# Splitting each group's maximum into three bf16 parts: on VectorE behind the join, where GpSimd did it

## The chip, the cores and the metric

One Trainium2 chip, all 8 cores running the same program on their own share of the data. The time is device microseconds of the slowest core, the median over runs. Within a core, TensorE, VectorE, ScalarE and GpSimd work through their own instruction streams and wait for one another through semaphores.

## What is computed

A transformer layer on x of shape (2, 1024, 128), fp32: layer norm, causal attention with 16 heads of 8 columns, an FP8 dense product beside it, and the residual sum.

```
xn = layernorm(x)
score = Q K^T / sqrt(8) + causal mask;  score = score - max(score, axis=-1)
p = exp(score) / sum(exp(score));       attention = (p V) WO
dense = fp8(xn / s_in) @ fp8(W / s_k) * (s_in * s_k) + bias
x = x + attention + dense
```

The maximum over a row's keys is subtracted before the exponential. To have this done by the matmuls that make the scores, the kernel takes the maxima first, in a pass of its own over the scores.

## The kernel before

Each core holds one batch's 1024 keys and a quarter of its queries (256, in 8 strips of 32). The 16 heads are worked in 4 groups of 4. Q and K are split into three bf16 parts each, whose products stand side by side in the 64 rows of an operand, so that bf16 matmuls give scores of nearly fp32 accuracy.

For each group g (0 to 3) the work is:

- **Units "A" (g, 0) to (g, 8)**: TensorE computes plain scores into one of three PSUM banks (`max_scores`, L782, and masks, L788), and VectorE reduces each bank to the negated maxima of its strips (`take_max`, L579; L576 for the last unit, which has two equal pieces). When a unit is reduced VectorE raises `bank_free`. TensorE may write unit u only when unit u-3 has been reduced (`wait_bank`). Units 5 and 7 take two reductions each.
- **The join** (`join_max`, L584): when the ninth unit of the group is reduced, VectorE joins two half maxima per strip into `neg_max` (128x8 fp32) and raises `max_joined`.
- **The split** (`split_max`, on GpSimd, L374 to L381): waits for `max_joined`, casts the value to bf16 (part 0), subtracts (rest in fp32, and part 1 in bf16), subtracts again (part 2), with a drain after each dependent step, and raises `max_ready`. The three parts add up to the fp32 maximum.
- **The fill "M" g** (`fill_queries_and_max`): TensorE spreads the parts of Q (L695), then waits for `max_ready`, and adds the parts of the maximum with 32 small matmuls (L727). ScalarE copies the result to `qm` (L463); for groups 0 and 3 VectorE copies the second pair of heads (L565) and raises `half_taken`.
- **Scores "S"**, TensorE (L815, mask L821), exponentials on ScalarE (L476), **values "P"** on TensorE (L836), the heads turned out (**"T"**, L797) and divided by their sums on VectorE (L589, L592).

The order of all this is one hand-written list, `ORDER`, which TensorE, VectorE and ScalarE all follow, each taking the entries that are its own. Around the joins it reads (A counts on by nine to a group; M0 is the fill of group 0, V the values' projection, Q and K fills of operands, D the dense product):

```
... K01 A A A K11 V A A Q3 M0 A A Q2 S A A S V A A S S P A
A P M1 A A A S P S A A P P S A S A S P P A A M2 A S A A S P S A A P P S S T P P M3 S P S D S P T P S
```

The three A after K01 are units 0 to 2 of group 1; two more follow V, then M0. The first two A of group 2 follow the second V, and the next two stand apart around "S S P". Group 3 begins with the A before and after the S that follows "A A P P S".

VectorE: behind the join of a group its queue goes on with the reductions of the next group's units (after the last join, with the first heads turned out). Between its reductions in group 0 it also cuts the queries (L555).

GpSimd: after setup it quantises the dense weights; then it copies the core's own part of x (L388), splits the maxima of group 0, does the large half of quantising x (`quantise_big`, L343 to L355), splits group 1, does the small half (`quantise_small`, L360 to L370), splits groups 2 and 3, and adds the bias to the dense product (L397). The dense product, TensorE's L847, needs the quantised x.

Of the kernel before, what the change touches and what calls it, by code (L numbers as in the profile page):

```python
# [9 lines left out]
ALU = mybir.AluOpType  # L10
# [14 lines left out]
NG = H // J  # L25
# [120 lines left out]
def layer_kernel(nc, xk, xq, wq, wk, wv, wo, wf, s_in, s_k, bias, consts_in, out):  # L146
    ctx = ExitStack()
    with ctx:
        def sb(name, shape, dt):
            return ctx.enter_context(nc.sbuf_tensor(name, shape, dt))  # L150

        def sem(name):
            return ctx.enter_context(nc.semaphore(name))
# [29 lines left out]
        neg_max = sb("neg_max", [128, NG, NS], fp32)  # L183
        max_rest = sb("max_rest", [128, NG, NS], fp32)
        max_parts = sb("max_parts", [128, NG, NS, NP], bf16)
# [68 lines left out]
        bank_ready = sem("bank_ready")  # L254
        bank_free = sem("bank_free")
        max_joined = sem("max_joined")
        max_ready = sem("max_ready")
        v_ready = sem("v_ready")
        v_copied = sem("v_copied")
# [61 lines left out]
        def _(pool):  # L321
# [19 lines left out]
            def quantise_big(src, n):  # L341
                w = src.shape[1]
                pool.tensor_scalar(f_a[:, 0:w], src, half_inverse[:, n:n + 1], FP8_TOP, ALU.mult, ALU.min)  # L343
                pool.drain()
                pool.tensor_scalar(f_a[:, 0:w], f_a[:, 0:w], -FP8_TOP, None, ALU.max)
                pool.drain()
                pool.tensor_copy(f8_big[:, 0:w], f_a[:, 0:w], saturate=False)
                pool.drain()
                pool.tensor_copy(f_c[:, 0:w], f8_big[:, 0:w])
                pool.drain()  # L350
                pool.tensor_scalar(f_b[:, 0:w], f_c[:, 0:w], -0.5, 0.5, ALU.max, ALU.min)
                pool.drain()
                pool.tensor_tensor(f_c[:, 0:w], f_c[:, 0:w], f_b[:, 0:w], ALU.subtract)
                pool.drain()
                pool.tensor_scalar(f_c[:, 0:w], f_c[:, 0:w], 2.0, None, ALU.mult)  # L355
                pool.drain()

            def quantise_small(src, dst, n):
                w = src.shape[1]
                pool.tensor_scalar(f_a[:, 0:w], src, inverse[:, n:n + 1], 1.0, ALU.mult, ALU.min)  # L360
                pool.drain()
                pool.tensor_scalar(f_a[:, 0:w], f_a[:, 0:w], -1.0, None, ALU.max)
                pool.drain()
                pool.tensor_copy(f8_small[:, 0:w], f_a[:, 0:w], saturate=False)
                pool.drain()
                pool.tensor_tensor(f_c[:, 0:w], f_c[:, 0:w], f8_small[:, 0:w], ALU.add)
                pool.drain()
                pool.tensor_scalar(f_a[:, 0:w], f_c[:, 0:w], OVERFLOW, 0.0, ALU.mult, ALU.mult)
                pool.drain()
                return pool.tensor_tensor(dst, f_c[:, 0:w], f_a[:, 0:w], ALU.add)  # L370

            def split_max(g):

                pool.wait_ge(max_joined, g + 1)  # L374
                minus = neg_max[:, g, :]
                pool.tensor_copy(max_parts[:, g, :, 0], minus)  # L376
                pool.drain()
                pool.tensor_tensor(max_rest[:, g, :], minus, max_parts[:, g, :, 0], ALU.subtract)
                pool.tensor_tensor(max_parts[:, g, :, 1], minus, max_parts[:, g, :, 0], ALU.subtract)
                pool.drain()  # L380
                pool.tensor_tensor(max_parts[:, g, :, 2], max_rest[:, g, :], max_parts[:, g, :, 1], ALU.subtract).then_inc(max_ready, 1)  # L381

            pool.wait_ge(f_loaded, 64)
            pool.wait_ge(factors_ready, 3)
            quantise_big(wf_sb[:], 1)
# [1 line left out]
            pool.wait_ge(xnT_ready, 2)  # L387
            pool.tensor_copy(f_x[:].rearrange("p (t k) -> p t k", t=KT), xnT_own)  # L388
            pool.drain()
            split_max(0)  # L390
            quantise_big(f_x[:], 0)
            split_max(1)
            quantise_small(f_x[:], x_fp8[:], 0).then_inc(x_quantised, 1)
            for g in range(2, NG):
                split_max(g)
            pool.wait_ge(bank_free, UNIT_AT["dense", 0] + 1)
            pool.tensor_tensor(dense_bias[:], dense[:], bias_sb[:].unsqueeze(1).broadcast_to([128, QT, D]),  # L397
                               ALU.add).then_inc(bias_added, 1)
# [94 lines left out]
        def _(dve):  # L493
# [88 lines left out]
            def join_max(g):  # L582
                dve.wait_ge(bank_free, UNIT_AT["A", g, NA - 1] + 1)
                dve.tensor_tensor(neg_max[:, g, :], part_max[:, g, 0, :], part_max[:, g, 1, :], ALU.min).then_inc(max_joined, 1)  # L584

            def finish_heads(g, u):
                bank = ps_a[:, u % A_RING, :]
# [11 lines left out]
            for op in PLAN:  # L599
                if op[0] == "A":  # L600
                    g, i = op[1:]
# [14 lines left out]
                elif op[0] == "turn out":  # L616
                    g = op[1]
# [279 lines left out]
def build_program(inputs):  # L897
    nc = bass.Bass("TRN2", target_bir_lowering=False)
    aps = []
    for name, a in inputs.items():  # L900
        aps.append(nc.dram_tensor(name, a.shape, mybir.dt.from_np(a.dtype), kind="ExternalInput").ap())
    out = nc.dram_tensor("out", (SQ, D), fp32, kind="ExternalOutput").ap()
    layer_kernel(nc, *aps, out)
    return nc
# [52 lines left out]
```

## Time and profile before

| | us |
|---|---|
| median of 3 runs | 66.16 (66.14 to 66.81) |
| the profiled execution | 66.32 |
| its span on the slowest core (core 5) | 64.7 |
| spans of the 8 cores | 62.8 to 64.7 |

| engine | busy us | share of the span | instructions |
|---|---|---|---|
| TensorE, matmuls | 55.3 | 85% | 1080 |
| VectorE | 37.4 | 58% | 104 |
| ScalarE | 38.5 | 60% | 57 |
| GpSimd | 27.5 | 42% | 67 |

The profile shows one execution, on its slowest core. All times within it count from the first instruction of the core; some 1.6 us of the execution's time lie outside the span. In the rows below PE is TensorE, PEld its weight loads, DVE VectorE, ACT ScalarE, POOL GpSimd, and L12 is line 12 of the kernel. Busy shares are averages over stages with different limits; what a change is worth is read from the waits of its own stage.

### The profile page before, as it was taken

How to read it: one execution, taken by the hardware profiler on the slowest of the kernel's cores; microseconds unless marked ns; L12 is line 12 of the kernel's file. 1: busy time of each engine (PE TensorE's matmuls, PEld its weight loads, DVE VectorE, ACT ScalarE, POOL GpSimd, SP SyncE). 2: the span in 40 equal slices, each digit the busy share in tenths (PEclk: the TensorE clock that was granted, in tenths of full speed). 3: DMA queues.
4: the chain of work that ended last, by engine and by line, in shares of the span. 5: the costliest groups of instructions: out<-in, count | busy, mean ns of one | idle time of the engine just before them, and what ended most of it. 6: DMA issues, size and time to landing. Idle time of an engine off the chain costs nothing.

```text
span 64.7 us, 2852 instructions; the slowest of 8 cores (62.8 to 64.7 us)
## 1 busy us (share of the span) xinstructions
PE 55.3 (85%) x1080; PEld 30.0 (46%) x1080; DVE 37.4 (58%) x104; ACT 38.5 (60%) x57; POOL 27.5 (42%) x67
## 2 busy tenths in 40 slices
PE   0999679989999899997999969899999889995330
PEld 0334153322325443765755546546675545672220
DVE  2017888638598468697977695819874024150330
ACT  0171199766335536977995663965879369982200
POOL 4999930677773002888869881300004004000000
PEclk9999999999999999999999999999999999999995
DMA  0493240001232220000000000000000000000002
GB/s 0 79 305 80 62 129 0 0 0 42 91 115 87 85 81 10 5 0 15 0 0 0 10 0 10 0 0 10 0 0 10 0 0 10 0 0 10 0 0 81
DMA packets 2620, 2.15 MB, mean 33 GB/s; under 512 B 816, under 2 KB 1968, under 8 KB 2608
## 3 DMA queue, kind: packets, MB, share of 16 engines
q1 hardware_dynamic: 2032, 1.71, 9.0%
q10 hardware_dynamic: 576, 0.27, 1.6%
q8 instruction: 9, 0.15, 1.0%
q14 instruction: 3, 0.02, 0.1%
HBM read 1.06 MB, written 0.13 MB: 18 GB/s over the span
## 4 chain that ended last, share of the span: by engine, by line
PE 72%; DMA 7%; issue 6%; DVE 5%; ACT 3%; SPq 1%; DVEq 0%; ACTq 0%
PE ps L782 18%; PE ps L836 15%; PE ps L695 9%; PE ps L815 8%; DMA xs<-xk 7%; PE ps L739 3%; PE ps L727 3%; PE ps L788 3%; PE ps L645 3%; PE ps L797 2%; PE ps L662 2%; PE ps L651 2%; ACT probs L476 2%; DVE stats L501 1%; PE ps L821 1%
## 5 line engine op out<-in xcount | busy, mean ns | idle before, releaser
L579 DVE TENSOR_REDUCE part_max<-ps 128x1 f32<-128x512 f32 (+2 forms) x40 | 21.3, 579 | 7.8 <-PE ps L782 4.6
L476 ACT ACTIVATE probs<-ps 128x1024 f32<-128x1024 f32 (+1 forms) x20 | 17.9, 939 | 1.9 <-PE ps L821 1.6
L836 PE MATMUL ps<-probs,vr 128*32 128x256 f32 (+7 forms) x256 | 10.6, 291 | 0.1
L815 PE MATMUL ps<-qm,kr 64*128 64x256 bf16 (+7 forms) x128 | 7.2, 224 | 0.7 <-issue 0.3
L782 PE MATMUL ps<-kr,qs 64*32 64x512 bf16 (+3 forms) x144 | 7.3, 330 | 0.5 <-issue 0.5
L633 PE MATMUL ps<-idle 128*128 128x512 bf16 x18 | 5.9, 498 | 1.6 <-DVE idle L494 1.6
L782 PE MATMUL ps<-k_first,q_first 32*32 32x512 f32 (+3 forms) x96 | 6.8, 489 | 0.4 <-DVE q_first L549 0.4
L376 POOL CAST max_parts<-neg_max 128x8 bf16<-128x8 f32 x4 | 0.8, 198 | 14.5 <-DVE neg_max L584 14.3
L836 PEld LDWEIGHTS ps<-probs,vr 128*32 128x32 f32 x256 | 5.3, 109 | 2.1 <-issue 0.8
L460 ACT ACTIVATE kr<-ps,marks 128x1024 bf16<-128x1024 f32 (+1 forms) x4 | 4.0, 1008 | 2.3 <-PE ps L695 2.3
L436 ACT ACTIVATE k_parts<-ps 128x512 bf16<-128x512 f32 x6 | 3.4, 591 | 3.1 <-PE ps L662 3.1
L815 PEld LDWEIGHTS ps<-qm,kr 64*128 64x128 bf16 x128 | 3.2, 94 | 4.4 <-issue 4.1
L788 PE MATMUL ps<-consts 64*32 64x128 bf16 (+1 forms) x128 | 4.5, 216 | 0.0
L633 PEld LDWEIGHTS ps<-idle 128*128 128x128 bf16 x18 | 2.1, 121 | 4.9 <-issue 4.1
L821 PE MATMUL ps<-consts 64*128 64x64 bf16 x64 | 4.2, 189 | 0.0
L782 PEld LDWEIGHTS ps<-kr,qs 64*32 64x32 bf16 x144 | 2.6, 90 | 2.9 <-issue 1.9
L463 ACT ACTIVATE qm<-ps 128x256 bf16<-128x256 f32 (+1 forms) x4 | 2.0, 492 | 3.1 <-PE ps L727 3.0
L501 DVE BATCH_NORM_STATS2 stats<-xs 128x6 f32<-128x128 f32 x8 | 1.7, 281 | 3.5 <-DMA xs<-xk 3.5
L589 DVE RECIPROCAL sums_inverse<-ps 128x8 f32<-128x8 f32 x4 | 0.8, 207 | 4.9 <-PE ps L797 4.9
L788 PEld LDWEIGHTS ps<-consts 64*32 64x32 bf16 (+1 forms) x128 | 3.2, 93 | 0.9 <-issue 0.5
L782 PEld LDWEIGHTS ps<-k_first,q_first 32*32 32x32 f32 x96 | 2.0, 103 | 3.3 <-issue 3.1
L323 POOL MEMSET kr<- 128x4096 bf16 x1 | 3.5, 3515 | 0.0
(91 smaller groups left out, 84.2 us busy)
## 6 DMA issues: line engine op xcount, KB each, us to landing
kr<-k_parts SPq DMA_DIRECT2D x12, 64.0 KB
xs<-xk SPq DMA_DIRECT2D x2, 256.0 KB, 4.1
x_own<-xq SPq DMA_DIRECT2D x1, 128.0 KB, 5.6
out<-y SPq DMA_DIRECT2D x1, 128.0 KB, 1.9
consts<-consts_in ACTq DMA_DIRECT2D x1, 73.0 KB, 3.7
w_sb<-wk ACTq DMA_DIRECT2D x1, 64.0 KB, 4.9
w_sb<-wq ACTq DMA_DIRECT2D x1, 64.0 KB, 5.6
w_sb<-wv ACTq DMA_DIRECT2D x1, 64.0 KB, 6.3
```

What stands on the lines that cost most here:

```text
L323: pool.memset(kr[:, NEAR:PAIRS, :], 1.0).then_inc(kr_set, 1)
L436: act.activation(k_parts[:, part, lot_keys(n)], ps[:, K_BANKS[n], :], ACT.Copy).then_inc(k_cut[n], 1)
L460: last = act.activation(kr[:, 2 * g:2 * g + 2, lot_keys(op[1][2])][:, pairs, :], slot[:, pairs, :], ACT.Identity, bias=marks[:, 0:1])
L476: act.activation(probs[:, n % P_RING, :].rearrange("p (b c) -> p b c", b=2)[:, :, 0:used], slot_banks(s)[:, :, 0:used], ACT.Exp, scale=SCA ...
L579: last = dve.tensor_reduce(flat[:, at:at + 1], bank[:, col:col + 128 * tiles], AX.X, ALU.max, negate=True)
L633: pe.matmul(bank, idle[:, 0:128], idle[:], start=True, stop=True)
L695: last = pe.matmul(banks[:, a, 0:moving.shape[1]], select[rows, side, pair // groups, part, :], moving, start=(part == 0), stop=last_one a ...
L782: last = pe.matmul(bank[STRIP * n:STRIP * (n + 1), col:col + tiles * 128], *operands, start=(m == 0), stop=not masked and m == len(pieces) ...
L788: last = pe.matmul(bank[STRIP * n:STRIP * (n + 1), col:col + 128], consts[rows, FOLD], consts[rows, MASK], start=False, stop=col == masked ...
L815: pe.matmul(banks[:, h, at:at + width(t)], tile_keys(2 * g + a, t)[rows], qm[rows, 2 * g + a, STRIP * t:SQ], start=(at == 0), stop=False, ...
L821: last = pe.matmul(banks[:, h, col:col + 2 * width(t)].rearrange("p (a q) -> p a q", a=2)[:, :, 0:STRIP], consts[rows, MASK], fold[rows], ...
L836: last = pe.matmul(ps_out[32 * j:32 * j + 32, STRIP * t:SQ], vr[:, t, VC * (J * g + j):VC * (J * g + j) + VW], probs[:, n % P_RING, at:at ...
```

## The change

The function `split_max` and its four calls leave GpSimd. The same four instructions are issued by VectorE at the end of `join_max`, right behind the join. In place of GpSimd's drains VectorE waits on semaphores that it raises itself: on `max_joined` before the cast, and on a new one, `max_cut`, before the first and before the last subtraction. TensorE's wait on `max_ready` stays as it is, and so does every other order.

```diff
+        max_cut = sem("max_cut")
@@ GpSimd
-            def split_max(g):
-                pool.wait_ge(max_joined, g + 1)
-                minus = neg_max[:, g, :]
-                pool.tensor_copy(max_parts[:, g, :, 0], minus)
-                pool.drain()
-                pool.tensor_tensor(max_rest[:, g, :], minus, max_parts[:, g, :, 0], ALU.subtract)
-                pool.tensor_tensor(max_parts[:, g, :, 1], minus, max_parts[:, g, :, 0], ALU.subtract)
-                pool.drain()
-                pool.tensor_tensor(max_parts[:, g, :, 2], max_rest[:, g, :], max_parts[:, g, :, 1], ALU.subtract).then_inc(max_ready, 1)
...
             pool.drain()
-            split_max(0)
             quantise_big(f_x[:], 0)
-            split_max(1)
             quantise_small(f_x[:], x_fp8[:], 0).then_inc(x_quantised, 1)
-            for g in range(2, NG):
-                split_max(g)
@@ VectorE
             def join_max(g):
                 dve.wait_ge(bank_free, UNIT_AT["A", g, NA - 1] + 1)
                 dve.tensor_tensor(neg_max[:, g, :], part_max[:, g, 0, :], part_max[:, g, 1, :], ALU.min).then_inc(max_joined, 1)
+                minus = neg_max[:, g, :]
+                dve.wait_ge(max_joined, g + 1)
+                dve.tensor_copy(max_parts[:, g, :, 0], minus).then_inc(max_cut, 1)
+                dve.wait_ge(max_cut, 2 * g + 1)
+                dve.tensor_tensor(max_rest[:, g, :], minus, max_parts[:, g, :, 0], ALU.subtract)
+                dve.tensor_tensor(max_parts[:, g, :, 1], minus, max_parts[:, g, :, 0], ALU.subtract).then_inc(max_cut, 1)
+                dve.wait_ge(max_cut, 2 * g + 2)
+                dve.tensor_tensor(max_parts[:, g, :, 2], max_rest[:, g, :], max_parts[:, g, :, 1], ALU.subtract
+                                  ).then_inc(max_ready, 1)
```

## Rows read from the trace of the kernel before

**Rows 1.** Page: the span's line; shares of the chain by engine.

```profile
span 64.7 us, 2852 instructions; the slowest of 8 cores (62.8 to 64.7 us)
...
PE 72%; DMA 7%; issue 6%; DVE 5%; ACT 3%; SPq 1%; DVEq 0%; ACTq 0%
```

**Rows 2.** Who waited for whom: us in total, times, longest.

```profile
POOL max_parts L376 <- DVE neg_max L584: 14.3, 3, 7.8
```

**Rows 3.** Timeline, GpSimd: start us, us, what; last steps of two splits.

```profile
33.83 0.21 POOL L381 TENSOR_TENSOR max_parts<-max_rest,max_parts 128x8 bf16<-128x8 f32 x1
...
49.84 0.21 POOL L381 TENSOR_TENSOR max_parts<-max_rest,max_parts 128x8 bf16<-128x8 f32 x1
```

**Rows 4.** Timeline, TensorE: matmuls that read the parts.

```profile
35.09 0.56 PE L727 MATMUL ps<-consts,max_parts 128*3 128x32 bf16 x32
...
50.60 0.51 PE L727 MATMUL ps<-consts,max_parts 128*3 128x32 bf16 x28
```

**Rows 5.** Timeline, VectorE: three small instructions.

```profile
11.06 0.15 DVE L540 RECIPROCAL inverse<-scales 128x2 f32<-128x2 f32 x1
11.32 0.17 DVE L542 TENSOR_SCALAR half_inverse<-inverse 128x2 f32<-128x2 f32 x1
11.40 0.15 DVE L543 TENSOR_TENSOR scale_both<-scales 128x1 f32<-128x1 f32 x1
```

**Rows 6.** Timeline, VectorE: joins and what follows; last fill.

```profile
24.64 0.17 DVE L584 TENSOR_TENSOR neg_max<-part_max 128x8 f32<-128x8 f32 x1
24.93 1.89 DVE L579 TENSOR_REDUCE part_max<-ps 128x1 f32<-128x512 f32 x3
27.37 1.29 DVE L579 TENSOR_REDUCE part_max<-ps 128x1 f32<-128x512 f32 x2 [0.56 <-PE ps L788]
...
32.11 0.22 DVE L584 TENSOR_TENSOR neg_max<-part_max 128x8 f32<-128x8 f32 x1
32.60 1.29 DVE L579 TENSOR_REDUCE part_max<-ps 128x1 f32<-128x512 f32 x2 [0.27 <-PE ps L782]
...
40.59 1.41 DVE L579 TENSOR_REDUCE part_max<-ps 128x1 f32<-128x512 f32 x2 [0.58 <-PE ps L782]
...
51.73 0.43 DVE L565 CAST qm<-ps 128x256 bf16<-128x256 f32 x1 [1.80 <-PE ps L727]
```

**Rows 7.** Timeline, VectorE, short windows: single reductions.

```profile
23.84 0.69 DVE L576 TENSOR_REDUCE part_max<-ps 128x2 f32<-128x512 f32 x1 [0.63 <-PE ps L788]
...
25.54 0.68 DVE L579 TENSOR_REDUCE part_max<-ps 128x1 f32<-128x512 f32 x1
...
32.60 0.69 DVE L579 TENSOR_REDUCE part_max<-ps 128x1 f32<-128x512 f32 x1 [0.27 <-PE ps L782]
```

**Rows 8.** Timeline, TensorE, short windows: score units.

```profile
24.68 0.40 PE L782 MATMUL ps<-kr,qs 64*32 64x512 bf16 x4
...
26.86 0.41 PE L782 MATMUL ps<-kr,qs 64*32 64x512 bf16 x8
...
33.73 0.41 PE L782 MATMUL ps<-kr,qs 64*32 64x512 bf16 x8
```

**Rows 9.** Chain in order of time: two releases by VectorE.

```profile
12.95 0.24 issue
...
60.52 0.04 issue
```

**Rows 10.** Timeline, GpSimd: the quantising of x.

```profile
19.63 0.40 POOL L388 CAST f_x<-xnT 128x256 bf16<-128x256 f32 x1
...
26.44 1.15 POOL L343 TENSOR_SCALAR f_a<-f_x,half_inverse 128x256 f32<-128x256 bf16 x1
...
31.03 0.73 POOL L353 TENSOR_TENSOR f_c<-f_c,f_b 128x256 f32<-128x256 f32 x1
31.92 0.86 POOL L355 TENSOR_SCALAR f_c<-f_c 128x256 f32<-128x256 f32 x1 [0.16 <-issue]
...
38.19 0.73 POOL L370 TENSOR_TENSOR x_fp<-f_c,f_a 128x256 bf16<-128x256 f32 x1
```

## The prediction

> **What bounds the kernel now.** I read four views, in this order. First the page: the core that ends last spans 64.7 us, and TensorE holds 72% of the chain that ended last against 5% for VectorE; GpSimd isn't in it at all [rows 1]. So an edit to GpSimd or VectorE counts only where TensorE stands waiting for one of them. Second, who waited for whom: the largest wait in the whole profile is GpSimd's own, 14.3 us before the first step of the split, waiting for the join of the maxima [rows 2]. That is GpSimd sitting idle; it costs nothing unless somebody waits for what it makes. Third, the two sides of the split: GpSimd writes the third part of group 1 at 33.83 to 34.04 and of group 3 at 49.84 to 50.05 [rows 3], and TensorE reads the parts from 35.09 and from 50.60 [rows 4]. The margins are 1.05 and 0.55 us, and neither TensorE row has idle time in front of it; the other two groups have larger margins. No group waits for its split. Fourth, VectorE's order of work around the joins, and the banks it hands back, which are what TensorE needs of it there.
>
> TensorE may write unit u of scores only when VectorE has reduced unit u-3. Two places show what this costs when it is tight. The last reduction of group 0 ends at 23.84+0.69=24.53 [rows 7], and the third unit of group 1, which needs that bank, starts at 24.68 [rows 8], although its two forerunners had gone at once; so a release reaches TensorE 0.14 to 0.15 us after the reduction's end. The chain shows releases by VectorE that were followed by TensorE after 0.04 us and after 0.24 us [rows 9]. I take 0.14 and keep 0.04 and 0.24 as bounds.
>
> **What the change removes.** From GpSimd, in each of four groups: a cast, three subtractions, two drains and a wait for the join. Nothing of this is on the path (above), so its removal is worth nothing by itself. No DMA moves, on no queue. The one indirect effect: after its copy of the queries at 19.63 to 20.03 GpSimd no longer waits for the join of group 0, and quantises x at once. That work takes 6.34 us for the large half (26.44 to 32.78) and 4.9 us for the small half (from the end of the second split at 34.04 to 38.92) [rows 3, 10]; from 20.1 it ends near 31.6 instead of 38.92. Only the dense product needs it, after 50.60 (it stands behind the parts of group 3 in TensorE's order), so nothing is gained. But GpSimd is now busy beside the join of group 0 and idle beside that of group 1, the reverse of before.
>
> **What it adds to VectorE.** Per group four small instructions in three dependent steps, each behind a wait on VectorE's own semaphore. The trace has no such cast or bf16 subtraction of 8 columns. Nearest are the join itself (0.17 us, same 128x8 tile) [rows 6] and a reciprocal and its dependent product: start to start 0.26 us for a first instruction of 0.15 us, which leaves some 0.10 us between the end of one and the start of its dependant; an independent one follows 0.08 us after the start of the one before [rows 5]. I take 0.17 per instruction. From the join's start: join 0.27, cast 0.27, first subtraction 0.08 (the second overlaps it), second subtraction 0.27, third 0.08, then the next reduction may start: 0.97 us. The low end takes 0.15 for each of the three that count: 0.91.
>
> The join beside GpSimd's 0.86 us instruction at 31.92 [rows 10] took 0.22 us and not 0.17 [rows 6]. So beside a busy GpSimd a small two-input instruction of VectorE costs 0.06 more. At group 0 I add that twice (the overlapped pair counts once): 0.12.
>
> Group 0. The reduction that started at 24.93 [rows 6] now starts at 24.64+0.97+0.12=25.73, late by 0.80 (0.62 at the low end, 0.86 with a third surcharge). Three reductions are queued behind the split back to back, so each is late by that. VectorE then had 0.56 us of idle time before 27.37 [rows 6]; the rest, 0.24, is taken up by TensorE being late too (next). The second of the three ends at 25.54+0.68=26.22 [rows 7], now 27.02. The fifth unit of group 1 needs its bank, and goes to TensorE together with the fourth at 26.86, as one row of eight matmuls [rows 8]. Now it can start at 27.02+0.14=27.16: **TensorE late by 0.30 us** (bounds 0.02 and 0.46).
>
> Group 1. The next reduction started at 32.60 [rows 6]. Now, with GpSimd idle, 32.11+0.97=33.08: late by 0.48 (low 0.42; high 0.54 if GpSimd still works). It ended at 32.60+0.69=33.29 [rows 7], so now 33.77; the fourth unit of group 2 needs its bank and goes with the third at 33.73 [rows 8]. Now 33.77+0.14=33.91: **late by 0.18 us** (bounds 0.02 and 0.34). The shift of group 0 moves both sides of this comparison, so the two add.
>
> Group 2. VectorE sat idle 0.58 us after the join, before 40.59 [rows 6]; the split fills 0.80 us after the join's end, so that reduction is 0.22 us late. Its bank is needed by the fourth unit of group 3, which TensorE reaches only after the twenty-four value products that follow the second: nothing.
>
> Group 3. Behind the split stand only the sums of the first heads, some 0.3 us late; VectorE's next work, the second pair of the last fill, has 1.80 us of idle time before it at 51.73 [rows 6]. Nothing. Were that cover gone, the 0.3 would be paid in full.
>
> **Sum.** 0.30+0.18=0.48 us, all of it TensorE waiting for a bank. TensorE has no later slack to win it back: ScalarE, the other feeder, works off what TensorE gives it, so it moves along. The profiled execution took 66.32 us (span 64.7 and 1.6 around it) and would take 66.8; against the median, 66.16+0.48=66.64, so 66.6 us. The bounds of the unknown costs give 0.04 to 0.80, that is 66.2 to 67.0.
>
> **The rivals.**
>
> *No change that can be measured (at most 0.2 us; 66.2 us).* The steps cost less than the join, or the release is nearer 0.04 us; then the fifth unit of group 1 is late by less than 0.1 and the fourth of group 2 not at all. For it: both stalls come only from margins of 0.65 and 0.45 us, and the second is exceeded by 0.18. Against it: 0.14 is seen where TensorE does wait. Chance 0.17. The Trainium skill, page "VectorE: DVE Perf Modes", section "The DRAIN you can't avoid", points to this rival: it says that a semaphore after each of a run of VectorE copies costs nothing over having none. By that rule three times 0.10 us fall away, each split ends 0.30 us sooner, and both late banks are in time (0.30-0.30 and 0.18-0.30); against it stand the 0.10 us of empty time at a dependent wait and the 0.08 us start to start of an independent instruction [rows 5].
>
> *The split stalls against GpSimd (67.8 us).* GpSimd now works on x at 24.64. From 20.16, in the order and with the offsets of before [rows 10], its subtraction runs from 24.75 to 25.48 and its product from 25.64 to 26.50. Were each small instruction of VectorE held until the running one of GpSimd is done, the cast would wait until 25.48 and end at 25.65, the first subtraction would wait until 26.50, and the next reduction would start at 26.50+0.08+0.27+0.08=26.93: 2.0 us late instead of 0.80. TensorE would be late by 26.22+2.0+0.14-26.86=1.5, in all by 1.7 us. For it: the join did get slower beside GpSimd. Against it: it ended at 32.33, while GpSimd's instruction went on to 32.78 [rows 6, 10], so it wasn't held. Chance 0.12. The Trainium skill, page "SBUF — State Buffer", section "SBUF: two separate sides", states such a hold: a VectorE instruction with two SBUF inputs and a GpSimd one that reads SBUF take a shared port pair from each other for a whole instruction. The row of the join beside GpSimd disagrees: 0.06 us longer, and done 0.45 us before GpSimd's instruction was.
>
> *Faster (65.3 us).* GpSimd's spans are rough. If the third part of group 1 really landed over 1.05 us later than its row ends, TensorE waited for it, and the split, done 0.97 us after the join's start and not 1.93, would win 0.9 us. It decides from that 1.05 us on. Against it: no idle time before any of the four fills. Chance 0.05.
>
> **How the numbers follow.** The forecast has 0.66: 0.52 for a loss of 0.2 to 0.66 us, 0.14 for more by the same mechanism. About 1% (0.66 us) is what a measurement of this kernel can tell from no change. Slower by over 1%: 0.14+0.12=0.26. Within 1%: 0.52+0.17=0.69. Faster: 0.05. The range takes in the no-change case and a part of the way to the stalled one, 66.1 to 67.3, and leaves out the faster and the stalled case (0.05+0.12); the forecast's own is 66.2 to 67.0.
>
> **What would show it.** In the profile after: four small instructions behind each join, about 0.8 us from the join's end to the next start, the first reduction of group 1 later by 0.7 to 0.9; the fifth unit of group 1 apart from the fourth, by 0.3, and the fourth of group 2 apart from the third, by 0.2; GpSimd done with x near 31.6; the reads of the parts no earlier relative to what stands before them. I am wrong if the pairs of units still start together, if a small instruction takes more than 0.25 us, or if a fill starts with less work before it.

## The result and the profile after

The changed kernel takes 67.62 us (median of 4 runs, 67.50 to 68.49) against 66.22 us for the kernel before on the same chip: ratio 1.026, 95% interval 1.021 to 1.031. It is slower by more than 1%, and 67.62 lies above the predicted range of 66.1 to 67.3. The forecast was 66.6. Medians here and below are over all executions, ratios over those in which neither half of the chip ran slow, so that the two can differ a little.

Page of the changed kernel: the span, one of the DMA queues that carry instructions, and the engines' shares of the chain.

```profile
span 66.2 us, 2851 instructions; the slowest of 8 cores (64.8 to 66.2 us)
...
q14 instruction: 4, 0.03, 0.2%
...
PE 65%; DVE 9%; issue 8%; DMA 7%; ACT 4%; SPq 1%; DVEq 0%; ACTq 0%
```

TensorE's share of the chain fell from 72% to 65%, VectorE's rose from 5% to 9% [rows 1]: VectorE now stands on the path. The queue of instructions has one packet more (4; the same line of the page before shows 3), which comes back below.

Timeline of VectorE on the slowest core, core 2 (its first join starts at 24.49; in the kernel before, core 5, at 24.64 [rows 6]).

```profile
24.49 0.17 DVE L570 TENSOR_TENSOR neg_max<-part_max 128x8 f32<-128x8 f32 x1
24.76 0.67 DVE L575 CAST max_parts<-neg_max 128x8 bf16<-128x8 f32 x1
25.54 0.17 DVE L577 TENSOR_TENSOR max_rest<-neg_max,max_parts 128x8 f32<-128x8 f32 x1
25.62 0.38 DVE L578 TENSOR_TENSOR max_parts<-neg_max,max_parts 128x8 bf16<-128x8 f32 x1
26.10 0.17 DVE L580 TENSOR_TENSOR max_parts<-max_rest,max_parts 128x8 bf16<-128x8 f32 x1
26.21 3.08 DVE L565 TENSOR_REDUCE part_max<-ps 128x1 f32<-128x512 f32 x5
...
33.09 0.17 DVE L570 TENSOR_TENSOR neg_max<-part_max 128x8 f32<-128x8 f32 x1
33.35 0.18 DVE L575 CAST max_parts<-neg_max 128x8 bf16<-128x8 f32 x1
33.64 0.17 DVE L577 TENSOR_TENSOR max_rest<-neg_max,max_parts 128x8 f32<-128x8 f32 x1
33.73 0.17 DVE L578 TENSOR_TENSOR max_parts<-neg_max,max_parts 128x8 bf16<-128x8 f32 x1
33.99 0.17 DVE L580 TENSOR_TENSOR max_parts<-max_rest,max_parts 128x8 bf16<-128x8 f32 x1
34.10 2.48 DVE L565 TENSOR_REDUCE part_max<-ps 128x1 f32<-128x512 f32 x4
```

L570 is the join, L575 to L580 are the split, L565 are the reductions. At group 1 the four instructions take 0.17 to 0.18 us each, and the next reduction starts 1.01 us after the join's start (33.09 to 34.10). At group 0 the cast takes 0.67 us and the third instruction 0.38, and the next reduction starts 1.72 us after the join. What was GpSimd doing?

Timeline of GpSimd, same core.

```profile
24.68 0.73 POOL L354 TENSOR_TENSOR f_c<-f_c,f_b 128x256 f32<-128x256 f32 x1
25.56 0.87 POOL L356 TENSOR_SCALAR f_c<-f_c 128x256 f32<-128x256 f32 x1 [0.16 <-issue]
...
30.79 0.73 POOL L371 TENSOR_TENSOR x_fp<-f_c,f_a 128x256 bf16<-128x256 f32 x1
```

Its subtraction runs from 24.68 to 25.41; the cast ends at 25.43. Its next product (each element times a constant, one input tensor) begins at 25.56; the third instruction of the split ends at 26.00, 0.44 us into it. x is quantised at 31.52, so GpSimd is idle by the second join. The cores meet GpSimd at slightly different moments: the subtraction held the cast on five cores, the third instruction of the split on two and the join itself on one, and on all eight the held instruction ended 0.02 to 0.04 us behind it.

Timeline of TensorE, same core: the fourth and fifth unit of group 1 (27.05, 27.64), the reads of the parts (28.82, 36.27), the third and fourth unit of group 2 (34.70), and a unit of group 2 further on (39.63).

```profile
27.05 0.40 PE L779 MATMUL ps<-kr,qs 64*32 64x512 bf16 x4 [0.26 <-DVE part_max L565]
27.64 0.40 PE L779 MATMUL ps<-kr,qs 64*32 64x512 bf16 x4 [0.20 <-DVE part_max L565]
...
28.82 0.56 PE L724 MATMUL ps<-consts,max_parts 128*3 128x32 bf16 x32
...
34.70 0.63 PE L779 MATMUL ps<-kr,qs 64*32 64x512 bf16 x8
...
36.27 0.56 PE L724 MATMUL ps<-consts,max_parts 128*3 128x32 bf16 x32
...
39.63 0.39 PE L779 MATMUL ps<-kr,qs 64*32 64x256 bf16 x5 [0.51 <-issue]
```

The fourth and fifth unit went together at 26.86 before [rows 8]. Now each stands in a row of its own, and both rows name what ended their idle time: VectorE's reduction. The row at 34.70 lasts 0.63 us and not 0.41 [rows 8]: its second half of four matmuls is 0.22 us late.

Timeline of ScalarE and VectorE, same core: they copy one pair of heads each out of the last fill.

```profile
52.90 0.38 ACT L449 ACTIVATE qm<-ps 128x256 bf16<-128x256 f32 x1 [1.05 <-PE ps L724]
...
53.28 0.42 DVE L551 CAST qm<-ps 128x256 bf16<-128x256 f32 x1 [1.79 <-PE ps L818]
```

The two copies need the same fill. Before, VectorE's started at 51.73 [rows 6], 0.01 us behind ScalarE's. Now it starts 0.38 us behind it, on all eight cores. The next but one scores wait for it, and TensorE's idle time before them is 0.44 us (0.13 before). Timeline of TensorE:

```profile
54.06 0.39 PE L812 MATMUL ps<-qm,kr 64*128 64x256 bf16 x4 [0.44 <-ACT probs L462]
```

Where the time went. Each number is the median over the eight cores of one profiled execution, in us from the start of the first join, so that what comes ahead of it doesn't enter: the first join's own start differs from profile to profile (median 24.07 to 24.78 us in these eight), by more than some of the terms looked for.

| kernel | reads of the parts, group 0 | group 1 | VectorE's last copy behind ScalarE's | first join to the end | median us | ratio to before |
|---|---|---|---|---|---|---|
| before | 3.20 | 10.45 | 0.01 | 39.39 | 66.22 | |
| changed | 4.30 | 11.80 | 0.38 | 41.22 | 67.62 | 1.026 |
| GpSimd later | 3.65 | 11.15 | 0.38 | 40.43 | 67.25 | 1.014 (1.005 to 1.022) |
| four waits | 4.31 | 11.81 | 0.01 | 40.96 | 67.71 | 1.022 (1.013 to 1.031) |
| both | 3.65 | 11.16 | 0.01 | 40.06 | 66.52 | 1.011 (1.005 to 1.016) |
| group 0 alone | 4.30 | 11.57 | 0.01 | 40.44 | 67.12 | 1.011 (1.004 to 1.019) |
| group 1 alone | 3.20 | 10.90 | 0.01 | 40.05 | 66.44 | 1.002 (0.997 to 1.007) |
| groups 2 and 3 alone | 3.20 | 10.45 | 0.01 | 39.52 | 66.26 | 1.002 (0.999 to 1.005) |

The chips differ: the kernel before gave 66.22 us beside the changed one, 66.39 beside "GpSimd later", "four waits", "group 0 alone" and "group 1 alone", 65.98 beside "both", and 66.23 beside "groups 2 and 3 alone". Ratios are to the kernel before on the same chip.

From the first join to the end the changed kernel takes 41.22 us against 39.39, 1.83 more: 1.10 at group 0, 0.25 at group 1, 0.31 at the last copy (0.44 less 0.13), and 0.21 in a stall of TensorE that belongs to no wait (below). They add up to 1.87.

### The profile page after: what moved, and what is told of

It reads as the page before. It is cut to its first block, busy times and chain, and to the rows that moved or that the text cites. A ratio compares the mean times of both kernels' runs of the same rounds, so it can differ in the third digit from the quotient of the medians.

```text
span 66.2 us, 2851 instructions; the slowest of 8 cores (64.8 to 66.2 us)
## 1 busy us (share of the span) xinstructions
PE 56.3 (85%) x1079; PEld 30.4 (46%) x1080; DVE 40.1 (61%) x120; ACT 38.4 (58%) x57; POOL 24.5 (37%) x51
## 4 chain that ended last, share of the span: by engine, by line
PE 65%; DVE 9%; issue 8%; DMA 7%; ACT 4%; SPq 1%; DVEq 0%; ACTq 0%
PE ps L779 17%; PE ps L833 14%; PE ps L812 8%; DMA xs<-xk 7%; PE ps L692 7%; PE ps L724 3%; PE ps L785 3%; PE ps L642 3%; ACT probs L462 2%; PE ps L794 2%; PE ps L648 2%; PE ps L736 2%; PE ps L659 1%; DVE stats L487 1%; PE ps L818 1%
## 5 line engine op out<-in xcount | busy, mean ns | idle before, releaser
L565 DVE TENSOR_REDUCE part_max<-ps 128x1 f32<-128x512 f32 (+2 forms) x40 | 21.1, 578 | 5.9 <-PE ps L779 3.2
L383 POOL TENSOR_TENSOR dense_bias<-dense,bias_sb 128x256 bf16<-128x256 bf16 x1 | 0.7, 672 | 24.1 <-DVE dense L611 24.1
L779 PE MATMUL ps<-kr,qs 64*32 64x512 bf16 (+3 forms) x144 | 7.9, 330 | 1.0 <-issue 0.5
L692 PE MATMUL ps<-q_parts,select 32*128 32x256 bf16 x42 | 3.4, 270 | 0.2 <-issue 0.2
```

The lines of the kernel that those rows point to most:

```text
L565: last = dve.tensor_reduce(flat[:, at:at + 1], bank[:, col:col + 128 * tiles], AX.X, ALU.max, negate=True)
L692: last = pe.matmul(banks[:, a, 0:moving.shape[1]], select[rows, side, pair // groups, part, :], moving, start=(part == 0), stop=last_one a ...
L779: last = pe.matmul(bank[STRIP * n:STRIP * (n + 1), col:col + tiles * 128], *operands, start=(m == 0), stop=not masked and m == len(pieces) ...
```

## Experiments

**1. GpSimd quantises x later.** The changed kernel, with one wait more.

```diff
+            pool.wait_ge(max_ready, 2)
             quantise_big(f_x[:], 0)
```

> The changed kernel, with one wait more: GpSimd begins to quantise x only when the split of group 1 is done, so that it stands idle beside the splits of groups 0 and 1. Theory of the held port: in the changed kernel the small instructions of group 0 lasted up to 0.67 us because an instruction of GpSimd was under way; with GpSimd idle each lasts 0.17 to 0.18, the next reduction starts 0.98 us after the join's start instead of 1.72, the fifth unit of group 1 is late by about 0.2 us instead of 0.9, and the kernel takes 66.9 us (0.7 less than 67.6). Rival, that the split is slow in itself behind a deep queue: the cast of group 0 stays near 0.6 us and the time at 67.6.

Measured: 67.25 us, ratio 1.014 against 1.026; from the first join to the end it takes 0.79 us less. Timeline of VectorE:

```profile
25.01 0.17 DVE L571 TENSOR_TENSOR neg_max<-part_max 128x8 f32<-128x8 f32 x1
25.28 0.18 DVE L576 CAST max_parts<-neg_max 128x8 bf16<-128x8 f32 x1
25.56 0.17 DVE L578 TENSOR_TENSOR max_rest<-neg_max,max_parts 128x8 f32<-128x8 f32 x1
25.65 0.17 DVE L579 TENSOR_TENSOR max_parts<-neg_max,max_parts 128x8 bf16<-128x8 f32 x1
25.92 0.17 DVE L581 TENSOR_TENSOR max_parts<-max_rest,max_parts 128x8 bf16<-128x8 f32 x1
26.02 3.08 DVE L566 TENSOR_REDUCE part_max<-ps 128x1 f32<-128x512 f32 x5
```

No instruction of group 0's split is held, the reduction starts 1.01 us after the join's start, and the parts of group 0 are read 3.65 us after it and not 4.30. The hold by GpSimd cost 0.65 us of TensorE's time. With it gone, the fourth and fifth unit of group 1 go in one row again, stretched to 0.62 us where it was 0.41: the fifth is late by some 0.2.

```profile
27.23 0.62 PE L780 MATMUL ps<-kr,qs 64*32 64x512 bf16 x8
```

**2. Four satisfied waits ahead of the last fill's wait on VectorE.** The changed kernel; a satisfied wait is one whose semaphore has long had its value.

```diff
                 elif op in SHARED:
+                    if op == ("fill", ("M", NG - 1)):
+                        for _ in range(4):
+                            dve.wait_ge(part_set, 1)
                     take_second_pair(op)
```

> The changed kernel, with four waits that are long satisfied put on VectorE in front of its wait for the last fill, in 1.8 us of idle time. Theory of the instruction fetch: the copy of the last fill starts 0.41 us after its wait ended because the longer program of VectorE has the edge of a fetched block just there; four instructions more move the edge ahead of the wait, the copy starts 0.06 us after it, the gap of TensorE before the next but one scores falls from 0.44 to 0.13 us and the time by 0.3 to 67.3 us. Rival, that the copy is late because its input or its port is: the 0.41 us stay, and the time at 67.6.

Measured: 67.71 us; the expected 67.3 didn't show. In the profile the mechanism did. Timeline of ScalarE and VectorE at the last fill:

```profile
53.47 0.38 ACT L449 ACTIVATE qm<-ps 128x256 bf16<-128x256 f32 x1 [0.78 <-PE ps L727]
53.48 0.42 DVE L551 CAST qm<-ps 128x256 bf16<-128x256 f32 x1 [1.16 <-PE ps L727]
```

Four instructions more, and the copy is on time on all eight cores; TensorE's idle time before the scores is 0.13 us on all of them. A delay that more instructions remove isn't one of data or of a port: it hangs on the place in VectorE's program. The time doesn't show it: a gain of 0.3 us is 0.5%, less than the interval of the ratio is wide (1.013 to 1.031), the 4 runs spread over 0.6 us, and on the slowest core the first join came at 25.50 us, 1.0 us later than in the changed kernel's profile. The stretch from the first join to the end, which leaves that start out, fell from 41.22 to 40.96 us.

**3. Both.** Edits 1 and 2 together.

> The changed kernel with both: GpSimd quantises x only after the split of group 1, and four satisfied waits stand ahead of the last fill's wait on VectorE. If the hold by GpSimd and the fetch are two separate terms, 0.65 and 0.3 us fall away of some 1.6: the reads of group 0's parts start 3.65 us after the join and not 4.30, the copy of the last fill 0.04 us after its wait, and what is left over the kernel before is 0.45 us at group 0 and 0.25 us at group 1: 66.9 us. If the two are one, only one of them falls away: 67.2.

Measured: 66.52 us against 65.98 for the kernel before on that chip, ratio 1.011, where the first edit alone gave 1.014 and the second 1.022. The reads come at 3.65, the copy is on time: in the trace the two are separate terms. The second can't be seen in the ratios (1.011 and 1.014 overlap); in the stretch from the first join it is 0.37 us (40.43 to 40.06). The time is 0.5 us over before, where 0.7 was expected from what is left, 0.45 at group 0 and 0.25 at group 1; the interval of the ratio (0.3 to 1.1 us) holds both.

**4. The groups one at a time.** The kernel before, with `join_max` splitting only some groups and GpSimd splitting the others where it did:

```diff
                 dve.tensor_tensor(neg_max[:, g, :], ...).then_inc(max_joined, 1)
+                if g not in [0]:      # [1]; [2, 3]
+                    return
+                ...                   # the split, as in the change
```

> The kernel before, with the split of group 0 alone on VectorE; GpSimd quantises x at once and splits groups 1 to 3 as before. If the loss sits at group 0 (hold by GpSimd, late banks, and waits of TensorE that its queue no longer hides): 0.9 to 1.1 us over before, 67.2 us. If the four groups cost alike: 0.35 us over before, 66.6.

> The kernel before, with the split of group 1 alone on VectorE. GpSimd is still quantising x beside it. By the late bank of the fourth unit of group 2 alone: 0.2 us over before, 66.4 us; with a hold by GpSimd's instruction on top: up to 0.5 us over, 66.7, and one of the four small instructions lasts over 0.3 us. If only group 0 costs anything: 66.2.

> The kernel before, with the splits of groups 2 and 3 on VectorE; groups 0 and 1 stay on GpSimd. By the margins of the banks (over 1.3 us at group 3's units, and only turned-out heads behind the last join) these two cost nothing: the reads of the parts of groups 1 and 3 stay 10.45 and about 25.4 to 26.0 us behind the first join, and the time is that of before within 0.1 us. If each split on VectorE costs its own length: 0.5 us or more over before. VectorE has 14 instructions more here and not 28, so the edge of the fetched block should not lie at the last fill: its copy starts 0.04 us after its wait.

Measured: group 0 alone 67.12 us, 0.73 over the kernel before on its chip (66.39; interval 0.3 to 1.3). The reads of group 0 come at 4.30 as in the full change, and 1.10 is still there at group 1 (11.57 less 10.45 is 1.12). Of the difference in time 0.9 to 1.1 was expected; from the first join to the end it is 1.05. Group 1 alone: 66.44, ratio 1.002; its reads come 0.45 us later and the end 0.66 us, of which 0.12 is the stall of TensorE described below. Its time shows next to nothing of that (0.1 us by the ratio, -0.2 to 0.4), and why is open. Groups 2 and 3: 66.26, ratio 1.002; neither the reads of the table nor the copy move, and the end by 0.13 us. So the cost isn't that of the instructions, which are the same in all four groups, but of what stands behind them.

Group 1 alone has GpSimd at work beside its join, and shows how one holds the other. Timeline of GpSimd and VectorE:

```profile
32.25 0.86 POOL L356 TENSOR_SCALAR f_c<-f_c 128x256 f32<-128x256 f32 x1 [0.16 <-issue]
...
32.43 0.23 DVE L584 TENSOR_TENSOR neg_max<-part_max 128x8 f32<-128x8 f32 x1
...
32.77 0.37 DVE L591 CAST max_parts<-neg_max 128x8 bf16<-128x8 f32 x1
...
33.24 0.17 DVE L593 TENSOR_TENSOR max_rest<-neg_max,max_parts 128x8 f32<-128x8 f32 x1
...
33.27 1.15 POOL L361 TENSOR_SCALAR f_a<-f_x,inverse 128x256 f32<-128x256 bf16 x1 [0.17 <-issue]
```

The join that started 0.18 us behind GpSimd's product ended 0.41 us into it; the cast, which started 0.52 us into the same product, was held until it was over (0.37 us where it is 0.18); the subtraction that had begun 0.03 us before GpSimd's next instruction wasn't held at all. Which instruction it is counts too. In the changed kernel the last subtraction of the split started 0.54 us into the same product (26.10 against 25.56) and took its usual 0.17 us; in no profile was a join or a subtraction of the split held that started later than 0.5 us into it. That the product holds such an instruction with its first half and a cast with its second would fit these; no run tests it.

**5. Twenty-eight satisfied waits and nothing else.** The kernel before, with as many instructions ahead of VectorE's last copy as the change adds:

```diff
                 elif op in SHARED:
+                    if op == ("fill", ("M", NG - 1)):
+                        for _ in range(28):
+                            dve.wait_ge(part_set, 1)
                     take_second_pair(op)
```

> The kernel before, with 28 long satisfied waits on VectorE in front of its wait for the last fill: as many instructions as the change adds, and no other part of the change. Theory of the instruction fetch: what counts is how many instructions stand ahead of the copy of the last fill; it starts 0.41 us after its wait ended, as in the changed kernel, where before it was 0.04; the time goes up by 0.3 us. Rival, that the late copy comes from the split itself or from a later TensorE: the copy follows its wait by 0.04 us and the time stays.

Measured: 66.50 us, ratio 1.009 (1.005 to 1.013). The copy starts 0.41 us behind its wait again, without a split anywhere on VectorE. The run doesn't price that alone, though: a satisfied wait took VectorE 0.07 us, so 28 took 1.9 us, more than the idle time they were put in, and on six cores VectorE came to the last wait late; there the copy starts up to 0.82 us behind ScalarE's. On the two cores where it was in time it is 0.38, as in the changed kernel.

So the 0.38 us comes with the number of instructions ahead. Counting VectorE's instructions, waits included, from its first as number 0, the late copy is number 187 in the changed kernel and in this one, 159 in the kernel before and 191 with four waits, where it is on time.

**6. TensorE's repeated waits left out.** A wait is left out when TensorE has waited for the same semaphore at this value or above:

```diff
         def _(pe):
+            reached = {}
+            def await_once(what, value):
+                if reached.get(what.name, 0) < value:
+                    reached[what.name] = value
+                    pe.wait_ge(what, value)
...
-                pe.wait_ge(...)
+                await_once(...)
```

> The kernel before, with TensorE's repeated waits left out: a semaphore that TensorE has already seen at this value or above isn't waited for again. Theory of the queue: each wait takes TensorE's sequencer some 0.05 us; where TensorE has work queued ahead it is hidden, where it has not it shows, as in the 0.33 us before the first scores (seven waits, of which two remain). The gap before the first scores falls to about 0.1 us, the reads of group 0's parts stay at 3.20 us after the join, and the time falls by 0.2 to 0.4 us. Rival, that the 0.33 us is something else: it stays.

> The changed kernel, with TensorE's repeated waits left out in the same way. In the changed kernel the reads of group 0's parts came 1.10 us later after the join than before, though the fifth unit was only 0.91 us late. Theory of the queue: once TensorE has stood at a bank, nothing is queued ahead, and the waits of the fill show; without most of them the reads come 4.1 us after the join and not 4.30, while in the kernel before the same edit leaves them at 3.20. Rival, that the 0.2 us is the lost overlap of two pairs of fills by itself: 4.30 stays.

Measured: on the kernel before 65.30 us, ratio 0.982 (0.974 to 0.990), faster: by 1.2 us by the ratio, where 0.2 to 0.4 was expected. Group 0's reads moved too, which wasn't expected, and the reads of group 1 come 0.43 us earlier (10.02). On the changed kernel 66.15, ratio 0.997 to the unchanged kernel before, 1.6% above its own counterpart. Timeline of TensorE in the shortened changed kernel, core 1:

```profile
25.76 0.40 PE L786 MATMUL ps<-kr,qs 64*32 64x512 bf16 x4
26.36 0.40 PE L786 MATMUL ps<-kr,qs 64*32 64x512 bf16 x4 [0.20 <-DVE part_max L565]
26.57 0.24 PE L792 MATMUL ps<-consts 64*32 64x128 bf16 x4
26.74 0.52 PE L699 MATMUL ps<-q_parts,select 32*128 32x256 bf16 x12
27.19 0.56 PE L731 MATMUL ps<-consts,max_parts 128*3 128x32 bf16 x32
...
28.19 0.50 PE L699 MATMUL ps<-q_parts,select 32*128 32x256 bf16 x6
28.62 0.39 PE L819 MATMUL ps<-qm,kr 64*128 64x256 bf16 x4
...
29.97 0.24 PE L792 MATMUL ps<-consts 64*32 64x128 bf16 x4 [0.54 <-issue]
```

The two fills in front of the parts (L699 x12) take 0.52 us. In the changed kernel the same twelve matmuls take 0.86 (median 0.84), though in both TensorE has just stood at a bank. In the kernel before, where it hadn't, they took 0.66. Timeline of TensorE, kernel before:

```profile
27.25 0.66 PE L695 MATMUL ps<-q_parts,select 32*128 32x256 bf16 x12
```

So the repeated waits in there show with 0.14 us in the kernel before and with 0.32 behind a stand at a bank. The parts are read 3.85 us after the join and not 4.30, while the same edit moves them from 3.20 to 3.06 in the kernel before: the loss at group 0 falls from 1.10 to 0.79 us. Some 0.1 of that is a shorter hold by GpSimd (the reduction starts 1.58 us after the join and not 1.67); the other 0.2 is waits that TensorE's queue had hidden and that show once it has run dry. The first scores (L819) now follow without the 0.33 us of idle time that they had in all kernels above, in which five satisfied waits stand ahead of them, 0.11 us from one to the next. The last row, idle with nothing to wait for, is the next subject. It stands on all eight cores here (0.54 to 1.09 us) and on three in the shortened kernel before (0.78), so a part of the 1.6% between the two is this stall and not the split.

**7. The same with 24 and with 48 waits at TensorE's very start.**

```diff
             await_once(idle_set, 1)
+            for _ in range(24):      # 48
+                pe.wait_ge(idle_set, 1)
```

> The kernel before with TensorE's repeated waits left out, and 24 satisfied waits on TensorE at its very start, where it has nothing to do until x has come. In the kernel without these 24, TensorE stood still for up to 0.9 us amid the units of group 1 on three of the eight cores, with nothing to wait for. Theory of the instruction fetch: that stall belongs to a place in TensorE's program counted from its start; 24 instructions more put it 24 instructions earlier in the work, where it may cost less or more, and it leaves the place where it was. If it isn't the fetch, it stays among the same matmuls. The time: 64.5 to 65.5 us.

> The same with 48 satisfied waits at TensorE's start instead of 24. Theory of the instruction fetch: the stall moves by another 24 instructions. If it isn't the fetch, it stays where it was. The time: 64.5 to 65.5 us.

Measured: 66.47 and 69.04 us, ratios 1.003 and 1.043, far from what was expected: I had taken TensorE's start for free. Timeline of TensorE with 48 waits:

```profile
6.79 6.43 PE L640 MATMUL ps<-idle 128*128 128x512 bf16 x18 [6.79 <-issue]
...
41.69 0.29 PE L791 MATMUL ps<-kr,qs 64*32 64x256 bf16 x4 [0.46 <-issue]
```

Its warming matmuls begin at 6.79 us, 5.3 us behind the wait at 1.47, and the work on x comes only behind them: 0.11 us for a wait that is satisfied. But the stall has moved as expected. It is gone from the masks of group 1, and stands in the units of group 2 on seven of eight cores, with 24 waits in the value products near there on three. Counted from TensorE's first instruction, matmuls, weight loads and waits together, the stalls with nothing to wait for are at number 699 with no extra waits (three cores), and at 1211 with 24 and with 48; in the kernel before and in the changed one they are at 1211 too (the row at 39.63 above), and on the slowest core of each at 1979. Whatever instruction stands at such a number is the one that is late.

The trace also has the packets of the two queues that carry instructions. In the kernel before and in the changed one, queue 8 carries nine packets of 16 KB on every core, one behind each of TensorE's numbers 187, 443, 699 and so on by 256 up to 2235, each 0.3 to 2.6 us behind it. Queue 14 carries one packet behind VectorE's late copy, 0.63 to 0.96 us after its start, on all eight cores of the changed kernel, and with 28 waits alone likewise (0.65 to 0.72). With four waits more it starts 0.2 us after to 0.3 us before the copy, and with a split of one group alone over 9 us after it. So these numbers are where the next block of instructions is fetched. But the packet starts only when the stall is over, and TensorE's packet before the stall had landed by then (on core 2 of the changed kernel at 38.03, the stall is from 39.12 to 39.63): what the engine waits for at the edge stays open.

**8. The 24 waits where they are hidden.**

```diff
-            for _ in range(WARM):
+            for n in range(WARM):
                 multiply_zeros(ps[:, OUT_BANK, :])
+                for _ in range(1 + (n % 3 == 2)):
+                    pe.wait_ge(idle_set, 1)
```

> The kernel before with TensorE's repeated waits left out, and 24 satisfied waits again, this time between the 18 warming matmuls at the start, one or two behind each, and not ahead of them. At the very start each wait took TensorE 0.11 us (48 took 5.32 us) and delayed all that follows. If a matmul of 0.3 us hides the wait behind it, the warming matmuls end near 7.5 us as without the waits, the first join comes near 24 us and not at 25 to 26, and the stretch from it to the end is that of the kernel with 24 waits at the start (37.9 to 39.0 us, the stall at the 699th instruction gone): 64.6 us. If the waits aren't hidden behind matmuls, the first join comes at 25 to 26 us and the time is 66.4.

Measured: 64.26 us (6 runs, 64.08 to 65.03), ratio 0.976 (0.970 to 0.981). Page and timeline of TensorE at its start:

```profile
span 62.4 us, 2798 instructions; the slowest of 8 cores (61.4 to 62.4 us)
...
PE 74%; DMA 8%; DVE 5%; issue 4%; ACT 3%; SPq 1%; DVEq 0%; ACTq 0%
```

```profile
1.60 6.35 PE L640 MATMUL ps<-idle 128*128 128x512 bf16 x18 [1.60 <-DVE idle L494]
```

The warming matmuls begin at 1.60 and end at 7.95 us with the waits between them, against 7.47 without; the next work starts once x is there. No core has the stall at number 699. It beats the kernel before by 2.4% and keeps the split on GpSimd. Whether it also beats the version without the 24 waits can't be told: 0.976 (0.970 to 0.981) and 0.982 (0.974 to 0.990) overlap.

## Why the prediction was wrong, point by point

**What bounds the kernel, and what the removal is worth: right.** GpSimd's idle 14.3 us was nothing, no fill waited for its split, and the gain from taking it off GpSimd is none. Groups 2 and 3 cost nothing, as forecast.

**The length of the split on VectorE: right where GpSimd is idle.** 0.97 us from the join's start to the next reduction was forecast, 1.01 measured. The Trainium skill, page "VectorE: DVE Perf Modes", section "The DRAIN you can't avoid", says of eight longer copies that a semaphore after each costs nothing extra. Carried over to these short instructions that would have given 0.30 less, and the trace disagrees: the cast ends at 33.53 and the subtraction that waits for it starts at 33.64, where the one behind it, with no wait, starts 0.09 us after that one's start.

**Group 1: right.** 0.18 us forecast, 0.22 in the matmuls' row and 0.25 in the table.

**Group 0, "So beside a busy GpSimd a small two-input instruction of VectorE costs 0.06 more": this step failed.** The place and the mechanism, a bank handed back late to the fifth unit of group 1, were right, and without the hold the fifth unit is some 0.2 us late as the sum had it (0.30 less the 0.12). But the hold is 0.65 us and not 0.12, and the cast with its 0.67 us is the sign of being wrong that the prediction named, a small instruction of more than 0.25 us. The reading behind the 0.06 was wrong. The join of group 1 lasted 0.22 us beside GpSimd's product at 31.92 [rows 6, 10], and I read from its end at 32.33, well before 32.78, that it wasn't held. It was: it ended 0.42 us into that product, and in the changed kernel VectorE's instruction ended 0.44 us into the same product. It cost only 0.06 there because it had started 0.20 us in and some of its own 0.17 us was still to run. What I took for a surcharge per instruction was the end of a hold that depends on when the two meet. The joins of group 1 on all cores of the kernel before bear this out: where they met that product, at 0.18 to 0.21 us into it, they ended 0.41 to 0.42 us into it. GpSimd's subtraction holds to its end: on all eight cores of the changed kernel the held instruction ended 0.02 to 0.04 us behind it. I had the rival that a small instruction is held to the end of GpSimd's, at 67.8 us with a chance of 0.12. It is nearer to the truth than the forecast, in time and in mechanism, but it had both waits last to the end of GpSimd's instruction: one did, and the other ended at half of the product. The Trainium skill, page "SBUF — State Buffer", section "SBUF: two separate sides", states an exclusive hold for the whole instruction. The trace agrees for GpSimd's two-input subtraction (25.41 and 25.43) and disagrees for its one-input product, which let a subtraction of VectorE go after 0.44 of 0.87 us.

**Missed: waits that the queue no longer hides.** The sum took TensorE to be late by exactly what the bank is late. It was later: 0.87 us at the fifth unit (median of the cores) and 1.10 at the reads behind it. Behind a stand at a bank the twelve matmuls of the two fills take 0.84 us (median) where they took 0.66, and 0.52 in both kernels without the repeated waits: so 0.19 us of the difference is waits that had been hidden. That they had been worked off ahead, while TensorE had matmuls queued, and that this queue has run dry behind the bank, is what fits. The 0.33 us before the first scores was of the same kind in the kernel before already.

**Missed: 28 instructions more on VectorE.** "VectorE's next work, the second pair of the last fill, has 1.80 us of idle time before it at 51.73 [rows 6]. Nothing." The idle time hid the split, but the program's length put the place where a block of instructions is fetched between the wait and the copy: 0.31 us of TensorE's time on every core. Four waits more take it away, 28 waits alone bring it.

**Not in the sum and only partly understood: TensorE's stall at its 1211th instruction.** It averaged 0.15 us per core in the profile of the kernel before and 0.36 in that of the changed one. With group 0 alone on VectorE it was 0.06, with group 1 alone 0.27, in both of which nothing of TensorE's program differs. It varies from core to core between 0 and 0.58. What sets its length stays open; each kernel was profiled once.

By these terms the forecast of 0.48 us becomes 0.22 (bank) + 0.65 (hold) + 0.23 (the rest at group 0, 0.19 of it exposed waits) + 0.25 (group 1) + 0.31 (fetch) = 1.66 us. Measured in the time: 1.7 us by the ratio (1.4 to 2.1), 1.4 by the medians.

## What to carry to other kernels

An instruction that is short alone is not short beside GpSimd: before moving small SBUF work to VectorE, look at what GpSimd does at that moment after the move, since taking work off GpSimd also moves what is left on it. Price a hold from when the two instructions end, not from how much longer one of them lasted. And a wait left out of a full engine's stream is worth more than it looks: here the repeated waits cost little while TensorE had matmuls to run, and showed as soon as it hadn't. Last, a difference of 0.3 us that the time can't show may be read from the stretch between two events inside the trace.

## What the runs showed of the hardware that was not expected

- A satisfied wait takes time on its own: 0.07 us on VectorE (28 in 1.9 us), 0.11 us on TensorE with nothing queued (48 in 5.3 us), and next to nothing on TensorE between matmuls of 0.33 us (24 in under 0.5 us).
- Stalls with nothing to wait for stand at fixed numbers of an engine's instructions, whatever the instruction: 187 on VectorE; 699, 1211 and 1979 on TensorE, and on one core of the shortened kernel before 1723, which are 256 times 2, 4, 7 and 6 behind 187. Each cost 0.15 to 1.1 us or nothing. A packet of instructions follows each of these numbers, so they are where a block is fetched; the packet comes after the stall, and what sets the stall's length is not known. The Trainium skill, page "Runtime: NRT & Kernel Launch", section "Instruction fetch mechanics", states that an engine's instructions are refilled in 16 KB blocks of 256, at a cost that is mostly hidden. TensorE's numbers and its nine packets of 16 KB agree with the first part. The runs disagree with the second where an engine is on the path that sets the end: the stall before VectorE's copy cost 0.31 us, and that of TensorE at the masks of group 1 0.54 us on one core.
- Moving such a place by 24 instructions cost no time that the runs show when they were put between TensorE's warming matmuls, and delayed the whole start when they stood ahead of them (ratios 0.976 and 1.003 for the same 24).
- GpSimd's product of 128x256 fp32 with one tensor input held VectorE's small two-input instructions until 0.41 to 0.44 us of its 0.86 were over, and a cast that came in its second half to its end; GpSimd's subtraction with two inputs held both kinds to its end.
